# Joining the end of one attention layer with the start of the next in a four-layer graph kernel

### What does this kernel compute?

```python
x = _layernorm(x + _L0_gnn_ref(x, adj, ...), axis=-1)   # 12-head attention, mask from adj
x = _layernorm(x + _L1_gnn_ref(x, adj, ...), axis=-1)   # 12-head attention, bias adj, output projection
x = _layernorm(x + _L2_gnn_ref(x, adj, ...), axis=-1)   # two sub-layers, one head, three products each
x = _layernorm(x + _L3_gnn_ref(x, adj, adj, ...), axis=-1)  # as L1, with other weights

# L1, and L0 in the same shape without the output projection:
q = (x @ Wq.T).reshape(B, N, 12, 32)
k = (x @ Wk.T).reshape(B, N, 12, 32)
v = (x @ Wv.T + bv).reshape(B, N, 12, 32)
a = softmax(einsum('bnhd,bmhd->bhnm', q, k) * SCALE + adj[:, None])
o = einsum('bhnm,bmhd->bnhd', a, v).reshape(B, N, 384) @ Wo.T + bo
```

### What does the change do?

The last four halves of layer 1 and the first four of layer 2 are emitted together, one step of the one and then one of the other, on each engine; which of the two leads is set for each engine and half. For that `half` becomes a generator that yields after each step, the semaphores' counts are computed ahead for each layer and selected at each step, and waits that reach back over the start of layer 2 are counted in layer 1 (`past`). The two layers share their buffers and four weight slots; the matrices of layer 2 are split in twelve pieces, one in a step, once layer 1 has made its last use of the slot. Layer 2 no longer waits for `y_ready` of layer 1. The other seams, from layer 2 to 3 and from 3 to 4, stay as they are, with the splits counted in pieces. The core of the diff:

```diff
 class Sem:
+    def past(self, L, i, n, k, k_before):
+        if is_graph(i, n):
+            return self.at(graph(i, n), k)
+        base, per = self.of[L.n - 1]
+        return base + (B + GP * i + n) * per + k_before
...
+SLOTS = 4
...
+        self.joined = n == 1
...
+    def alias(self, other):
+        o = other
+        self.probs, self.v, self.pT, self.oT = o.probs, o.v, o.pT, o.oT
+        self.edge, self.kq_parts, self.kq_stack, self.shifted = o.edge, o.kq_parts, o.kq_stack, o.shifted
...
+    def weight(self, part, m, c):
+        if m < SLOTS:
+            return (self.w_hi, self.w_lo)[part][:, m, c, :]
+        return (self.more_hi, self.more_lo)[part][:, m - SLOTS, c, :]
...
+SPLITS = {(0, 5): (0, 0), (0, 6): (0, 1), (0, 7): (0, 2), (0, 8): (1, 0), (0, 9): (1, 1), (0, 10): (1, 2),
+          (1, 1): (2, 0), (1, 2): (2, 1), (1, 3): (2, 2), (1, 4): (3, 0), (1, 5): (3, 1), (1, 6): (3, 2)}
+def split_at(L, i, b, s):
+    return SPLITS.get((b, s)) if L.joined and isinstance(i, int) and i < 0 else None
+def both(first, second):
+    for _ in zip_longest(first, second):
+        pass
-def halves(eng, half):
-    half(-1, 0, False, False, False, True)
-    half(-1, 1, False, False, True, True)
-    half(0, 0, False, True, True, True)
-    half(0, 1, True, True, True, True)
+def halves(eng, L, half, following, start_leads):
+    if not L.joined:
+        drain(half(-1, 0, False, False, False, True))
+        drain(half(-1, 1, False, False, True, True))
+        drain(half(0, 0, False, True, True, True))
+        drain(half(0, 1, True, True, True, True))
     with eng.Fori(1, PAIRS - 1) as i:
...
+    ends = [half(PAIRS - 1, 0, True, True, True, False), half(PAIRS - 1, 1, True, True, False, False),
+            half(PAIRS, 0, True, False, False, False), half(PAIRS, 1, False, False, False, False)]
+    if not following:
+        for steps in ends:
+            drain(steps)
+        return
+    starts = [following(-1, 0, False, False, False, True), following(-1, 1, False, False, True, True),
+              following(0, 0, False, True, True, True), following(0, 1, True, True, True, True)]
+    for end, start, leads in zip(ends, starts, start_leads):
+        both(*((start, end) if leads else (end, start)))
...
+        def run(eng, program, start_leads):
+            parts = [program(L) for L in layers]
+            for L, (prepare, body) in zip(layers, parts):
+                select(L.n)
+                if not L.joined:
+                    prepare()
+                if not L.attn:
+                    body()
+                    continue
+                halves(eng, L, body, parts[L.n + 1][1] if L.joins else None, start_leads)
...
 SyncE, half:
-                    if cur and later:
-                        wait_apart(sp, kept, kept.at(graph(i, b), 1))
+                    if later and (cur or L.joined):
+                        wait_apart(sp, kept, kept.past(L, i, b, 1, 1))
...
+                    if before_it(L, i, b) and b == 0:
+                        load_biases()
...
+                    if L.joined and isinstance(i, int) and i == 0:
+                        for k in range(end + GP * b, end + GP * b + GP):
+                            load_matrix(k)
...
 TensorE, project:
-                        pe.wait_ge(w_lo.h, w_lo.base + (len(L.mats) if kind == VALUES else kind + 1))
+                        pe.wait_ge(w_lo.h, w_lo.base + KC * (len(L.mats) if kind == VALUES else kind + 1))
...
 TensorE, half, ahead of the transposes of a head:
+                            if before_it(L, i, n - 1) and h < 2:
+                                pe.wait_ge(pt_act.h, pt_act.base)
+                                pe.wait_ge(pt_dve.h, pt_dve.base)
...
+            run(pe, program, (False, False, True, True))
...
 ScalarE, at the end of a step of half (VectorE does the low part a step later):
+                        part = split_at(L, i, b, s)
+                        if part:
+                            if part[1] == 0 and part[0] < SLOTS - 1:
+                                done = min(KC * (part[0] + 1), PROJ_USES)
+                                act.wait_ge(proj_full.h, proj_full.past(L, -1, 1, None, done))
+                            split(*part)
+                        yield
...
+            run(act, program, (True, True, True, True))
...
+            run(dve, program, (False, False, True, True))
```

More of the change, by code:

```diff
@@ L11 @@
 from contextlib import ExitStack
+from itertools import zip_longest
 import concourse.bass as bass
@@ L155, in __init__ @@
         self.n_bias = {0: 4, 1: 2, 2: 10, 3: 2}[n]
[L157 to L192, removed]
-        else:
[L194 to L203, removed]
@@ new lines, in share, with rows_of_heads, alloc_first @@
+    def share(self, tiles, weights, turned, norm):
+        self.x, self.res, self.adj, self.y = tiles
+        self.w_hi, self.w_lo = weights
+        self.xTs, self.norms = turned, [norm]
+    def rows_of_heads(self, sb):
+        rows = [P, GP, QT * H, 1] if self.proj else [P, NH, QT]
+        for name in ("negmax", "total", "rz"):
+            yield sb(f"L{self.n}_{name}", rows)
+    def alloc_first(self, sb):
+        self.negmax, self.total, self.rz = self.rows_of_heads(sb)
+        self.neg_beta = sb("L0_neg_beta", [P, 1])
+        self.kq_bias = sb("L0_kq_bias", [P, 2, KC])
@@ new lines, in alloc_late @@
+    def alloc_late(self, sb):
+        self.negmax, self.total, self.rz = self.rows_of_heads(sb)
+        self.probs = sb("L_probs", [P, NPB, QT, N])
+        self.v = sb("L_v", [P, T, D])
+        self.v_bias, self.o_bias = sb("L_v_bias", [P, D])[:], sb("L_o_bias", [P, D])[:]
+        self.pT = sb("L_pT", [P, NPT, QT, N])
+        self.oT = sb("L_oT", [P, GROUPS, N])
+        self.rz_wide = sb("L_rz_wide", [P, QT, D])
+        self.onT = sb("L_onT", [P, 2, GROUPS, N], F32R)
+        self.absmax = sb("L_absmax", [P, GP, QT * H, 1])
+        self.fold = sb("L_fold", [P, QT, N // 2])
+        self.folded = sb("L_folded", [P, FOLDS, QT, FOLDED])
@@ new lines, in alloc_units @@
+    def alloc_units(self, sb):
+        n = "L2_"
+        self.more_hi, self.more_lo = (sb(f"{n}w_{part}", [P, len(self.mats) - SLOTS, KC, D], F32R)
+                                      for part in ("hi", "lo"))
+        self.norms = [*self.norms, Norm(sb, n + "sub_")]
+        self.h = sb(n + "h", [P, T, D])
+        self.hp = sb(n + "hp", [P, 3, T, D])
+        self.rows = sb(n + "rows", [P, SUBS, 5, D])
+        self.e, self.delta = sb(n + "e", [P, QT, N]), sb(n + "delta", [P, QT, N])
+        self.dT = sb(n + "dT", [P, 6, P])
+        self.rowmax, self.negmax = sb(n + "rowmax", [P, QT]), sb(n + "negmax", [P, QT])
+        self.total, self.dsum = sb(n + "total", [P, QT]), sb(n + "dsum", [P, QT])
+        self.diag, self.rdel = sb(n + "diag", [P, T]), sb(n + "rdel", [P, T])
+        self.scr = sb(n + "scr", [P, P])
+        self.c = sb(n + "c", [P, QT, D])
@@ L299, in first_unit, with before_it @@
     return (i, UNITS, SUBS * n - 1)
+def before_it(L, i, n):
+    return L.joined and isinstance(i, int) and GP * i + n < 0
 def is_graph(i, n):
@@ L407, in build, with alloc @@
             L.first = sum(len(before.mats) for before in layers[:n])
+            L.joins = n + 1 < len(layers) and layers[n + 1].joined
+        weights = [sb(f"L_w_{part}", [P, SLOTS, KC, D], F32R) for part in ("hi", "lo")]
+        turned = [sb(f"L_xT{end}", [P, 2, KC, N], F32R) for end in ("", "_odd")]
+        norm = Norm(sb, "L_out_")
         for L in layers:
+            L.share(shared, weights, turned, norm)
+        layers[0].alloc_first(sb)
+        layers[1].alloc_late(sb)
+        def alloc(fill):
             with ExitStack() as own:
-                L.alloc(lambda name, shape, dt=F32: own.enter_context(nc.sbuf_tensor(name, shape, dt)), shared)
+                fill(lambda name, shape, dt=F32: own.enter_context(nc.sbuf_tensor(name, shape, dt)))
+        alloc(layers[1].alloc_early)
+        layers[0].alias(layers[1])
+        layers[3].alias(layers[1])
+        alloc(layers[2].alloc_units)
         def enter(L):
@@ L472, in unit_x, with select @@
             return pt_ps[c // 2][:, N * (c % 2):N * (c % 2) + N]
-        def begin():
+        for L in layers:
+            enter(L)
             for s in sems:
-                s.base, s.per = s.credit, 0
+                s.of.append((s.base, s.per))
+            leave(L)
+        for s in sems:
+            s.of.append((s.base, s.per))
+        def select(n):
+            for s in sems:
+                s.base, s.per = s.of[n]
+        def run(eng, program, start_leads):
[8 more added lines that the diff above has]
+                halves(eng, L, body, parts[L.n + 1][1] if L.joins else None, start_leads)
+            select(len(layers))
         block = ctx.enter_context(nc.Block())
@@ L482, in _, with program @@
         def _(sp):
-            begin()
             for b in range(GP):
                 sp.sem_inc(stored[b].h, 16)
-            for L in layers:
```

(204 more changed lines are left out.)

119 lines of the change are left out of this document (48 added, 71 removed).

### Where does the old version spend its time?

The page is one execution under the profiler, slowest core; times in us unless marked ns, Lnnn a source line. Parts: engine busy times, 40 slices in busy tenths (PEclk is TensorE's granted clock), DMA queues, the critical chain, the costliest instruction groups (busy, mean ns, idle before and its releaser), DMA issues. The chain is left out here.

```text
span 3662.8 us, 100581 instructions
## 1 busy us (share of the span) xinstructions
PE 3507.7 (96%) x26752; PEld 3126.7 (85%) x26752; DVE 2945.5 (80%) x10104; ACT 2404.0 (66%) x7672; POOL 1941.7 (53%) x2700
## 2 busy tenths in 40 slices
PE   7999999969999999996999999999996999999998
PEld 6888888858888888885988888989886888989996
DVE  5888888867887878785888888888895788888887
ACT  6888888858888888882322222323224888888886
POOL 2222222226776767672545444545453676767775
PEclk9999999989999999997999999999998999999999
DMA  5555555545455555542011001101103464646563
GB/s 154 145 149 149 149 149 150 147 119 139 116 141 121 137 125 130 132 110 93 26 35 33 30 31 35 33 25 35 35 23 83 113 143 118 144 120 143 121 142 81
DMA packets 204177, 376.00 MB, mean 103 GB/s; under 512 B 31664, under 2 KB 138416, under 8 KB 203952
## 3 DMA queue, kind: packets, MB, share of 16 engines
q1 hardware_dynamic: 203952, 373.81, 40.4%
HBM read 96.87 MB, written 50.33 MB: 40 GB/s over the span
## 5 line engine op out<-in xcount | busy, mean ns | idle before, releaser
L1056 ACT ACTIVATE L_probs<-L_shifted,L_negmax 128x256 f32<-128x256 f32 x2304 | 1150.7, 506 | 90.5 <-DVE L_negmax L1248 82.6
L1248 DVE CUSTOM_DVE_ANT_0 L_shifted<-scores,L_edge 128x256 f32<-128x256 f32 x2304 | 877.0, 420 | 383.6 <-PE scores L815 265.5
L687 POOL TENSOR_TENSOR L_fold<-L_shifted 128x256 f32<-128x256 f32 x768 | 606.8, 790 | 410.3 <-DVE L_negmax L1248 340.5
L838 PE MATMUL probsT<-ident,L_probs 128*128 128x128 f32 x4608 | 698.0, 274 | 9.0 <-ACT L_pT L1069 4.6
L718 POOL TENSOR_TENSOR L_hp<-L_hp,L_rows 128x384 f32<-128x384 f32 x384 | 408.9, 1072 | 440.5 <-ACT L_hp L1107 438.9
L1069 ACT ACTIVATE L_pT<-probsT 128x512 f32<-128x512 f32 x960 | 563.4, 587 | 23.8 <-PE probsT L838 23.7
L838 PEld LDWEIGHTS probsT<-ident,L_probs 128*128 128x128 f32 x4608 | 534.6, 141 | 19.5 <-ACT L_probs L1056 8.2
L815 PE MATMUL scores<-L_kq_stack 96*128 96x256 f32 x2304 | 504.8, 301 | 15.8 <-DMA L_kq_stack<-L_kq_parts 10.7
L750 PE MATMUL proj<-L_w_hi,L_xT_odd 128*128 128x384 f32 x1728 | 489.4, 348 | 0.7 <-ACT L_hp L1107 0.6
L1107 ACT ACTIVATE L_hp<-proj 128x384 f32<-128x384 f32 x384 | 189.0, 493 | 456.6 <-PE proj L750 456.4
L750 PE MATMUL proj<-L_w_hi,L_xT 128*128 128x384 f32 x1728 | 487.1, 347 | 0.6 <-DVE L_v L1220 0.4
(11 more groups left out here) (117 smaller groups left out, 7197.7 us busy)
## 6 DMA issues: line engine op xcount, KB each, us to landing
L_kq_stack<-L_kq_parts SPq DMA_DIRECT2D x768, 192.0 KB, 4.0
L_kq_stack<-L_kq_parts SPq DMA_DIRECT2D x768, 96.0 KB, 2.2
x_after<-y SPq DMA_DIRECT2D x96, 384.0 KB, 2.7
x_tiles<-x_after SPq DMA_DIRECT2D x96, 384.0 KB, 3.2
adj_tiles<-adj SPq DMA_DIRECT2D x128, 256.0 KB, 3.4
x_tiles<-x SPq DMA_DIRECT2D x32, 384.0 KB, 3.1
out<-y SPq DMA_DIRECT2D x32, 384.0 KB, 4.3
stage<-L_gnn_Wk SPq DMA_DIRECT2D x3, 576.0 KB, 7.9
```

The costliest lines, as they stand in the source:

```text
L687: g_.tensor_tensor(L.fold[:], L.shifted[:, h % NSH, :, 0:N // 2], L.shifted[:, h % NSH, :, N // 2:N], ALU.add).then_inc(fold_half.h, 1)
L838: mm = t_.transpose(pt_ps[h % 2][:, N * kt + P * q:N * kt + P * q + P], L.probs[:, h % NPB, q, P * kt:P * kt + P], ident[:])
L1056: ins = a_.activation(L.probs[:, s % NPB, q, :], L.shifted[:, s % NSH, q, :], ACT.Exp, scale=-1.0, bias=L.row_of(L.negmax, b, s, q), accum ...
L1248: ins = v_.tensor_tensor_reduce(L.shifted[:, h % NSH, q, :], sc_ps[h % 2][:, N * q:N * q + N], L.edge[:, QT * (n % GP) + q, :], 1.0, FMAX, ...
```

### How fast was the old version?

| | us |
|---|---|
| time, median of 3 runs (lowest to highest) | 3661.12 (3658.45 to 3663.63) |
| the profiled execution: its own time | 3664.51 |
| the profiled execution: its span | 3662.8 |
| TensorE busy | 3507.7 (96%) |
| VectorE busy | 2945.5 (80%) |
| ScalarE busy | 2404.0 (66%) |
| GpSimd busy | 1941.7 (53%) |

### What was predicted before the run?

TensorE was taken to set the pace; its 60 us at the seam plus 10% for waits make 66 us in place of 90, a gain of 24 us: 3637 us, 8 times in 10 between 3630 and 3647 us.

### Did it help?

Faster: a run takes 0.56% less time than it did.

The changed kernel takes 3641.49 us (median of 5 runs, 3637.28 to 3645.6) against 3661.12 us (3658.45 to 3666.36) for the kernel before. The ratio is 0.9944, with a 95% interval of 0.993 to 0.9959: 19.6 us less by the medians.

The account below looks back on a forecast made before the run.

Parts of the forecast that it names:

- The limit and the place: Layer 1 to layer 2, 740 to 830 us: TensorE sets the pace around it but is busy only 61.59 us there.
- a slow clock: Granted clock 0.50 from 780 to 799 us; the 6 us of projections from 793 us could shrink by about 2 us.
- 28.4 us of idle time: TensorE's idle time from 740 to 830 us, between layers 1 and 2, which the change could win back.
- 6 us for waits: Estimated waits of TensorE while layers 1 and 2 overlap: 10% on its 60 us, giving 66 us.
- TensorE's 60 us: TensorE work at the seam, 61.59 less 2 us, to fit beside 57.17 us of VectorE and 52.57 us of ScalarE.
- a gain of 24 us: At the seam of layers 1 and 2: 66 us in place of 90, giving 3637 us.
- The reason given for the waits: Splits of 3.73 and 2.90 us fall into two full VectorE halves, 5.4 us free; values' projection waits for four matrices.
- The other side: Layers 1 and 2 wait at every step, four halves lose 9 us each: 36 lost against 28 won, 3669 us; slower 0.05.

### Why was the prediction right?

**The limit and the place.** The prediction said that TensorE sets the pace at the seam, that it idles 28.4 us in 90 us there, and that a slow clock costs some 2 us more. That held: in the changed kernel TensorE works 20.2 us more in the same 90 us, and the kernel is 19.6 us faster, 3641.49 against 3661.12 us, inside the range of 3630 to 3647 us.

**The main cause.** The kernel is faster because the steps of layer 2's first halves stand between the steps of layer 1's last ones, and so fill the time in which TensorE had waited. In the profiled executions the seam, from graph 28 of layer 1 to graph 4 of layer 2, takes 209.6 us in place of 235.1 us, 25.5 us less. Two runs show that most of this is the order. With everything else kept, but all four ends emitted before the four starts, the seam took 231.4 us and the kernel 3662.89 us, a ratio of 1.0004 (0.9995 to 1.0014) to the kernel before; TensorE idled 23.3 us of the 90, 10.65 us of it in one wait for the first input. With each end half followed by its start half as a whole, the seam took 228.8 us and the kernel 3658.65 us, 0.9995 (0.9985 to 1.0004), with 19.3 us idle. Step by step the idle time is 8.2 us. The removed wait for the whole layer, the shared buffers and the early split of the weights are what makes the order possible; without it they shorten the seam by 3.7 us, and the kernel's time not measurably. On which engine's stream the order matters most was not separated: all streams change together, SyncE's with the loads among them.

**The terms of the sum.** The prediction added up 28.4 us of idle time and 2 us for the clock, took off 6 us for waits (10% of TensorE's 60 us) and got a gain of 24 us. For the seam that sum came out close, 25.5 us, but in part by luck, since two of its terms were too small and cancel. The waits that remain are 8.2 us in the 90 us, in place of 6 us. Against that TensorE's busy time in the seam fell by 5.2 us for the same matmuls, from 205.76 to 200.54 us, where the sum had 2 us, and that although a stretch of 10 us still runs at a granted clock of 0.83; how much of the 5.2 us is the clock was not separated.

**The term that was left out.** The time fell by 19.6 us and not by 25.5 us, because the kernel got slower outside the seam, which the prediction put at nothing. The two profiled spans differ by 18.9 us, so 6.6 us were lost outside it, 3.4 us of them in the rest of layer 2: from graph 4 to graph 28 it takes 638.6 us in place of 635.2 us. Four of the five other kernels with the new code need 637.8 to 638.5 us there, whether their halves are interleaved or not, so it is not the order that costs this. What does was not found. This split rests on one profiled execution of each kernel; the 4 us between the forecast and the measured gain lie within the uncertainty of the ratio, 0.993 to 0.9959 or about 15 to 26 us.

**The reason given for the waits.** The prediction laid them to the weight splits, which fall on a VectorE that is nearly full, and to the values' projection that waits for all four matrices. The runs bear this out for a small part only. With the pieces of three matrices cut to 8 columns, the number of instructions kept, TensorE still idled 6.8 us and the kernel took 3644.12 us. With the projection waiting for three matrices, its wait of 1.9 us and the dip of the clock went, other waits grew, 7.2 us stayed idle and the kernel took 3641.84 us. What holds the last 7 to 8 us was not settled. They are many short waits, for VectorE's low parts of keys and queries and for the transfers of their stack; that they come from the two streams standing in lockstep was only argued.

**The other side.** The way to a slower kernel that the prediction weighed, streams that hold each other up by 9 us in each of four halves, did not come about: in the changed kernel the longest wait of TensorE in the seam is 1.9 us.

### What carries over to other kernels?

Where one stage drains and the next fills, count the idle time of the busiest engine over the whole seam; here 20.3 of its 29.3 us came back, and 5.2 us of busy time with them. The order must be fine: whole halves of the two stages side by side brought 6.3 us of the seam where single steps brought 25.5 us, though the overlap was allowed and the buffers were there. Compare two kernels between marks that stand for the same work, stage by stage: the total here hides that the seam won more than the kernel did. And an experiment that shortens work by leaving out instructions can change the time of a loop far away; keep their number, and look whether the gain lies in the stretch that was touched.

### What was not expected of the hardware?

VectorE waits about 4.5 us once in every turn of layer 2's loop, for nothing that the view of waits names, in the kernel before (42.2 us from 1000 to 1500 us) and in the changed one (39.9 us). With 12 instructions less on VectorE, and 12 on ScalarE, ahead of that loop and the loop's own code unchanged, the wait is not there and the kernel takes 3620.0 us; with the same work in as many instructions as before it is back, and the kernel takes 3644.12 us. Of these 24 us, 9.3 us lie in layer 2 between graphs 4 and 28 (628.5 against 637.8 us) and 10.8 us in the same part of layer 3 (791.6 against 802.4 us). There the same kind of wait is smaller in the faster of the two, 16.4 us from 1850 to 2350 us against 35.0 us. TensorE is busy 499.60 of 500 us in layer 2 without the wait and 496.05 us with it.

The view of DMA queues shows what goes along with the wait. From 1000 to 1500 us it lists packets, megabytes and a share of time for a queue of the kind "instruction" in the changed kernel:

```profile
q14 instruction: 46, 0.38, 0.2%
```

The kernel before has 48 of these packets in the stretch, and every other kernel with the wait 46 or 48; the one without the wait has none. Two of them fall between 1046.1 and 1050.6 us, while VectorE of the changed kernel stands still for 4.52 us. In layer 4, from 2950 to 3450 us, no kernel has such packets and none has the wait. So in layer 2 the wait goes with the loading of instructions in the loop. The view does not tell for which engine they are loaded, and in layer 3 the kernel with the shorter waits moves as many of them, 39 against 36. Why 12 instructions ahead of the loop decide it was not found.
